# Dummy transposes in the gaps that the plan leaves on TensorE

### What does this kernel compute?

```python
x = x + attn(layernorm(x), w_qkv, w_o)                  # softmax(q k^T / sqrt(32)) v, 16 heads
z = swapaxes(layernorm(x))
u = silu(conv4(in_proj_w @ ctx) + conv_b)
dt, Bm, Cm = split(x_proj_w @ u)                        # 16, 16, 16 rows
delta = softplus(dt_proj_w @ dt + dt_proj_b)
state = state * exp(delta * A) + delta * u * Bm         # 512 steps, 512 x 16 states
x = x + swapaxes((sum_n(state * Cm) + D * u) * silu(z))
h = gelu(bitlinear(layernorm(x), w_fc))                 # 512 -> 2048
x = x + bitlinear(h, w_proj)                            # 2048 -> 512
```

### What does the change do?

When the planner places a TensorE item, it now also takes down how long the engine would stand idle before it, counted from the time at which both the engine and the item's bank are free. Half of that, divided by 0.11 us, is the number of dummy transposes for that item. On the chip, TensorE waits for the bank as before, then transposes the 128x128 identity that many times into the first 128 columns of the bank, and only then waits for the item's inputs and computes it. The orders of all engines and the banks of all items stay as they are. The first half of a split item (`first`) gets the dummies, the second gets none.

```diff
+FILL, FILL_US = 0.5, 0.11
...
         begun[engine][queue] += 1
         left -= 1
         out[engine].append(item)
+        if (engine, item) in last_use:
+            room, n = bank()
+            fill[item] = int(FILL * max(0.0, at - max(room, free[engine])) / FILL_US)
+            place[item] = n, held[n][-1] if held[n] else None
+            held[n].append(last_use[engine, item])
+            if item[0] in ("xt", "ht_ffn"):
+                for who in ("act", "dve") if turns else ():
+                    before[who, item] = before[who, item] + [(who, turns[-1])]
+                turns.append(item)
         if engine == "sp":
             free[engine] = at + 0.1
...
-        if (engine, item) in last_use:
-            n = bank()[1]
-            place[item] = n, held[n][-1] if held[n] else None
...
-    return out, place
-
-
-ORDER, PLACE = plan()
+    return out, place, fill
+
+
+ORDER, PLACE, FILLS = plan()
...
+            def stand_by(*item):
+
+
+                bank_free(*item)
+                for _ in range(FILLS[item]):
+                    nc.tensor.transpose(bank(*item)[:, 0:P], ident[:], ident[:])
+
             for kind, *a in ORDER["pe"]:
                 first = kind == "first"
                 if first:
                     kind, *a = a[0]
+                if first or kind not in W_KINDS:
+                    stand_by(kind, *a)
                 if kind == "ln1b":
                     b, t = a
                     n, i = TASK[kind, b, t], LT * b + t
                     pe.wait_ge(ln1_done, i + 1)
-                    bank_free(kind, *a)
```

More of the change, by code:

```diff
@@ L659, in plan @@
     over = {}
-    turns, place = [], {}
+    turns, place, fill = [], {}, {}
     held = [[("dve", ("scan", PIECES - 1))] if n in DA_BANKS else [] for n in range(8)]
@@ L1663, in _ @@
                     pe.wait_ge(stack_in[p % 2], 160 * (p // 2 + 1))
-                    bank_free(kind, p, n)
                     dst = bank(kind, p, n)
```

### Where does the old version spend its time?

The page is one execution under the profiler, slowest core; times in us unless marked ns, Lnnn a source line. Parts: engine busy times, 40 slices in busy tenths (PEclk is TensorE's granted clock), DMA queues, the critical chain, the costliest instruction groups (busy, mean ns, idle before and its releaser), DMA issues.

```text
span 1163.7 us, 18250 instructions
## 1 busy us (share of the span) xinstructions
PE 987.3 (85%) x5652; PEld 737.4 (63%) x5652; DVE 956.9 (82%) x1351; ACT 808.1 (69%) x1539; POOL 623.8 (54%) x509
## 2 busy tenths in 40 slices
PE   6857988789988999788999877586698889889997
PEld 3335765557755677655568656464577777778875
DVE  6458699884689976897997899899999999999654
ACT  5534787765488666798776998746988878884432
POOL 1257367764336667546665762476655555554411
PEclk8878989899989999889999986688898999899999
DMA  6215552444325653333464361430111110000000
GB/s 204 95 37 168 186 163 84 132 129 155 106 84 167 198 164 109 101 106 121 129 197 157 95 220 50 154 119 14 49 49 36 32 34 22 33 19 10 19 19 19
DMA packets 59358, 115.87 MB, mean 100 GB/s; under 512 B 8880, under 2 KB 13232, under 8 KB 58240
## 3 DMA queue, kind: packets, MB, share of 16 engines
q1 hardware_dynamic: 59264, 114.70, 31.4%
HBM read 90.42 MB, written 24.25 MB: 99 GB/s over the span
## 4 chain that ended last, share of the span: by engine, by line
PE 48%; DVE 21%; issue 11%; POOL 9%; ACT 8%; DMA 1%; SPq 1%; DVEq 0%; POOLq 0%; ACTq 0%
PE ps L1642 9%; PE ps L1710 6%; DVE hb L1804 5%; PE ps L1723 5%; PE ps L1784 5%; PE ps L1656 4%; PE ps L1682 4%; DVE y_acc L1826 4%; POOL hb L1253 3%; PE ps L1695 3%; PE ps L1774 3%; PE ps L1764 2%; DVE m_col L1900 2%; DVE fh L2030 2%; PE ps L1668 2%
## 5 line engine op out<-in xcount | busy, mean ns | idle before, releaser
L1253 POOL TENSOR_TENSOR hb<-du,b_bc 128x1024 f32<-128x1024 f32 (+1 forms) x160 | 313.4, 1978 | 175.0 <-PE ps L1710 174.2
L1804 DVE TENSOR_TENSOR_SCAN hb<-ps,hb 128x1024 f32<-128x1024 f32 (+1 forms) x128 | 257.7, 2015 | 31.2 <-ACT ps L1382 21.8
L1382 ACT ACTIVATE ps<-delta,a_neg 128x511 f32<-128x511 f32 (+2 forms) x320 | 180.0, 598 | 76.3 <-DVE hb L1804 69.1
L1710 PE MATMUL ps<-ident,hb 128*128 128x128 f32 x1088 | 169.6, 299 | 49.1 <-DVE hb L1804 20.3
L1826 DVE SCALAR_TENSOR_TENSOR y_acc<-ps,ct,y_acc 128x512 f32<-128x512 f32 x256 | 182.6, 742 | 29.2 <-PE ps L1710 28.2
L1710 PEld LDWEIGHTS ps<-ident,hb 128*128 128x128 f32 x1088 | 135.2, 153 | 80.2 <-issue 42.2
L1493 ACT ACTIVATE p_q<-ps,m_col 128x512 f32<-128x512 f32 (+3 forms) x256 | 131.4, 526 | 27.7 <-DVE m_col L1900 24.9
L1642 PE MATMUL ps<-xn_t,w_ring 128*128 128x512 f32 x256 | 124.4, 632 | 3.7 <-DVE tmp L1881 1.8
L1682 PE MATMUL ps<-ident,p_q 128*128 128x128 f32 x640 | 97.6, 298 | 22.7 <-ACT p_q L1493 17.9
L1509 ACT ACTIVATE p_t<-ps 128x512 f32<-128x512 f32 x160 | 87.8, 597 | 40.2 <-PE ps L1682 39.6
L1774 PE MATMUL ps<-t_fc,xq_hi 128*128 128x512 f32 x256 | 106.4, 416 | 10.0 <-DVE xq_lo L2015 6.5
(11 more groups left out here) (147 smaller groups left out, 1953.2 us busy)
## 6 DMA issues: line engine op xcount, KB each, us to landing
w_ring<-in_w_attn SPq DMA_DIRECT2D x32, 512.0 KB, 3.8
qk_d<-hl SPq DMA_DIRECT2D x64, 256.0 KB
q_st<-qk_d SPq DMA_DIRECT2D x128, 128.0 KB, 2.7
b_bc<-bc_d SPq DMA_DIRECT2D x48, 256.0 KB, 3.5
k_st<-qk_d SPq DMA_DIRECT2D x64, 128.0 KB, 2.7
k_st<-qk_d SPq DMA_DIRECT2D x128, 64.0 KB, 2.3
x_in<-in_x SPq DMA_DIRECT2D x16, 256.0 KB, 3.1
raw_fc<-in_w_fc SPq DMA_DIRECT2D x4, 1024.0 KB, 7.9
```

Of the source, the lines that this page charges most:

```text
L1253: nc.gpsimd.tensor_tensor(piece_of(e, hi, lo).rearrange("p (a n) -> p a n", a=2), du[b % 2][:, 2 * h:2 * h + 2, lo:hi], b_bc[:, i % BC_RIN ...
L1382: ins = nc.scalar.activation(factors(j, hi, lo)[:, (hi - lo) * m + start:(hi - lo) * (m + 1)], delta[b % 2][:, et, lo + start:hi], ACT.Exp ...
L1710: mm = nc.tensor.transpose(bank(kind, *a)[:, P * et:P * et + P], piece_of(2 * r + et // 2, hi, lo)[:, at:at + P], ident[:])
L1804: v.tensor_tensor_scan(h, d, h, 0.0, ALU.mult, ALU.add).then_inc(scan_done, 1)
```

### How fast was the old version?

| | before |
|---|---|
| median of 3 executions | 1167.27 us (1163.96 to 1167.78) |
| the profiled execution | 1165.5 us, its span 1163.7 us |
| mean granted clock of TensorE | 0.921 |
| TensorE busy (matmuls) | 987.3 us, 85% of the span, 5652 instructions |
| VectorE busy | 956.9 us, 82% |
| ScalarE busy | 808.1 us, 69% |
| GpSimd busy | 623.8 us, 54% |

### What did the forecast say?

TensorE was taken to bound the kernel for about half of its span; 1167 us, less 16 us from a higher clock, plus 11 us for misplaced dummies, gave 1162 us, 8 times in 10 between 1143 and 1184 us.

### Faster or slower?

New time over old: 0.9958, so close to no change.

The changed kernel takes 1162.61 us, median of 20 executions (1155.93 to 1167.52), against 1167.30 us of the kernel before, also 20 (1162.73 to 1173.01). The ratio is 0.9958, 95% interval 0.9941 to 0.9976: 0.42% faster. The profiled execution has a span of 1161.9 us and a mean granted clock of 0.952.

A forecast was written before the change was run, and what follows sets the result against it.

The forecast's parts named there:

- The sum: Whole kernel: 1167 us, less 16 us of clock gain, plus 11 us of dummy cost, gives 1162 us.
- The change removes no work. It adds dummies: On TensorE: the same work stays, and dummies fill half of the planned gaps, some 88 us in 800 instructions.
- The clock of TensorE: On TensorE: dummies hold the clock up in about half of some 184 us at half clock, giving back 33 us.
- Its worth for the end: At the kernel's end: 33 us of TensorE's time, by its 48% of the chain, bring 16 us.
- The cost: Where the chip has no gap: a quarter of the dummies adds 22 us to TensorE, about 11 us to the end.
- The rival by which the plan's gaps are absent: Planned gaps mostly absent or too short on chip: half the dummies delay the chain, about 1183 us; slower by over 0.3%: 0.37.

The follow-up runs named there:

- only the early dummies: Changed kernel keeping only the 329 dummies of the first 665 us, waits moved, against the kernel before: 1163.88 us, ratio 0.9960.
- the middle: Changed kernel keeping only the 180 dummies at 685 to 817 us, waits moved, against the kernel before: 1164.85 us, ratio 0.9981.
- the late dummies: Changed kernel keeping only the 35 dummies behind 1100 us, waits moved, against the kernel before: 1164.12 us, ratio 0.9961.

### Why the time was right and most of its reason wrong

**The time.** 1162 us was forecast, with 0.45 for faster, and 1162.61 us measured against 1167.30, ratio 0.9958. The sum reached that number by another road than the kernel took, so that it came within 1 us was luck.

**The main cause is the order of two waits of TensorE; the dummies are not needed for the gain.** To put dummies ahead of an item, the change moves the wait for its PSUM bank from behind the waits for its inputs to ahead of them. It does so in every kind of item but `proj`, where it stood first already, and also in the 874 of 926 items that get no dummy; only the second parts of split items lose the wait instead. Where the change is described as waiting for the bank "as before", this is what it leaves out. With the waits in that order, none dropped and no dummy, the kernel took 1163.71 us beside 1167.50 us of the kernel before, ratio 0.9957 (0.9937 to 0.9977). The whole change on the same chip took 1162.20 us, 0.9956 (0.9931 to 0.9981). Moved waits without dummies on another chip gave 0.9930 (0.9905 to 0.9954). Dropping only the bank waits of the second parts of split items gave 1.0000.

**The step that failed** is "The change removes no work. It adds dummies", with the sum built from the dummies only: the diff's moved waits were left out of it as if they were neutral.

**The clock of TensorE was foreseen nearly, its worth for TensorE a little too high.** The forecast was that half of 184 us at half clock would go and give back 33 us of TensorE's time. It fell to 112 us in the profile, and TensorE's busy time without the dummies fell from 987.3 us to between 954.1 and 965.9 us, 21 to 33 us, depending on whose the overlaps of neighbouring matmuls are. From 50 to 100 us TensorE was busy 33 of 50 us at a clock of 0.77, and with dummies 45 of 50 us at 0.93. The Trainium skill, TensorE: Matmul & The Clock Gate, Part 1, puts it so that throttled is the default state, and activity releases it. The trace agrees.

**Its worth for the end was mis-sized.** 33 us were turned into 16 us by TensorE's 48% of the chain, less 11 us for dummies in the wrong place, net 5. Beside the kernel with the order of the waits alone the net is 1.5 us, which the intervals don't tell from 0. With the waits as before (but for the 52 items with dummies) the dummies gave 0.9967 (0.9941 to 0.9993), 2.5 us by the medians and some 4 us by the ratio. So dummies and order don't add up: alone 0.33% and 0.43%, together 0.44%. Why the one takes away the worth of the other was not isolated. A share of the whole chain is no exchange rate, since the clock was lowest where TensorE held up least. From 0 to 89 us of the kernel before 24 us at half clock went away and the stretch grew from 89.4 to 92.2 us, as chains of dummies of 4 us each stand between small products there with no idle time behind them: the product behind them started at 64.2 us in place of 54.1. From 679 to 786 us 44 us at half clock went away for 3.8 us, 1.7 of which the order alone gives too, with VectorE busy 90 to 93% of 700 to 800 us.

**The cost was of the right kind, its size was not measured by itself.** There were 544 dummies and not 800, but their busy time (74.0 us) is near the 88 us foreseen. The plan's gap is not the chip's in places: 19 dummies at 225 us took 4.00 us at a clock of 0.55 with no idle time on either side, where the kernel before waited 3.19 us. The clock from 200 to 400 us, lower than before (0.91 for 0.93, 0.93 for 0.97), can't be put down to the dummies: one execution with the order of the waits alone has 0.90 and 1.00 there. The rival by which the plan's gaps are absent and the kernel ends at 1183 us didn't come, as the half-clock time fell by 72 us and not by little.

**What stays open** is how the order becomes some 4 to 5 us. Its direct worth is small. A wait costs 62 ns less where the weight load itself carries it, and with the new order 15 more of the waits for which TensorE stood idle over 0.2 us are of that kind (0.9 us), about 30 more with the shorter ones (some 2 us), not all of them on the chain. Another part may go with the clock, without any dummy: the median is 0.925 with the order alone against 0.921, which is 174 us at half clock in place of 184. Over the 28 executions of the kernel before on that chip the time rises by 0.32 us per us at half clock, so that 10 us go with 3 us. That is a correlation, and not what removing such time is worth: the changed kernel has 78 us less of it on the same chip, and only 5 us less time. In the profiled executions of the two kernels with moved waits and no dummies the half-clock time is lower mainly from 679 to 786 us, 41 us for 55 (the one with only the early dummies has 51, the one without the second parts' waits 48). Why was not isolated. Dropping 16 waits changed neither clock nor time, so not every small shift does it.

### What carries over to other kernels?

When a change needs a wait moved to make room for something, run the moved wait alone first: here it gave as much as the whole change. Gains of parts that add up to more than the whole point to what the parts share: with only the early, the middle or the late dummies the gains were 0.40, 0.19 and 0.39%, 0.98% together against 0.42% of the whole. Dummies are best tried where TensorE's own next work sets the end and a real wait precedes it: with 14 of them ahead of the last product the last stretch was 1.5 us shorter. The 544 together raised the clock by 0.03, and beside the moved waits that gave nothing that could be resolved.

### What did the runs show of the hardware?

The place of a wait has a price. The wait that comes first in the program is carried by the item's first weight load itself; the others stand on separate instructions ahead of it. The load starts 53 ns (median) after the end of the releasing instruction where the last wait to be met is its own, and 116 ns after it where a separate instruction carries it. This is over the weight loads before which TensorE stood idle for more than 0.2 us and the release fell into that time; the two figures are the same within 2 ns in the profiles of all ten kernels. The kernel before has 56 of the dear kind and 50 of the cheap one, the kernel with only the order changed 41 and 65. The Trainium skill, Perfetto Trace Analysis, section Identifying Dependency Chains, states that an instruction that waits on several engines may have event-semaphore instructions ahead of it for the additional wait conditions. The trace agrees and adds the price, some 62 ns.

Timeline of the kernel before, then of the kernel with only the order changed: an item that waits for a scan of VectorE, and one that waits for its bank.

```profile
98.47 2.28 DVE L1804 TENSOR_TENSOR_SCAN hb<-ps,hb 128x1024 f32<-128x1024 f32 x1
...
100.80 0.20 PEld L1710 LDWEIGHTS ps<-ident,hb 128*128 128x128 f32 x2 [2.54 <-DVE hb L1804]
...
148.89 1.40 DVE L1826 SCALAR_TENSOR_TENSOR y_acc<-ps,ct,y_acc 128x512 f32<-128x512 f32 x2
...
149.75 0.19 PEld L1668 LDWEIGHTS ps<-k_st,q_st 128*128 128x128 f32 x1 [2.19 <-issue]
```

```profile
97.00 2.28 DVE L1796 TENSOR_TENSOR_SCAN hb<-ps,hb 128x1024 f32<-128x1024 f32 x1
...
99.40 0.20 PEld L1709 LDWEIGHTS ps<-ident,hb 128*128 128x128 f32 x2 [2.60 <-issue]
...
147.47 1.40 DVE L1818 SCALAR_TENSOR_TENSOR y_acc<-ps,ct,y_acc 128x512 f32<-128x512 f32 x2
...
148.26 0.19 PEld L1670 LDWEIGHTS ps<-k_st,q_st 128*128 128x128 f32 x1 [2.14 <-DVE y_acc L1818]
```

From the end of the scan to the load it is 0.05 us before (98.47 + 2.28 = 100.75) and 0.12 us with the order changed (97.00 + 2.28 = 99.28): here the new order costs. From the start of the reader of the bank to the load it is 0.86 us before and 0.79 us after: here it saves as much. The profile names the releaser where the load carries the wait and writes "issue" where a separate instruction does, so "issue" before a weight load can hide a real wait, as these two lines show.
